# Attention shares turned by one TensorE product a chunk, two elementwise steps moved to GpSimd, all engines in a new order

## The chip, the cores and the metric

One core of one Trainium2 chip runs the kernel. Its engines are TensorE (PE in the profile; its weight loads are PEld), VectorE (DVE), ScalarE (ACT), GpSimd (POOL) and SyncE (SP, which only issues DMAs here). The metric is the device time of one execution in microseconds (us); lower is better.

## The reference

Two blocks of attention-like mixing and feed-forward, each followed by a residual sum and a layer norm over 128 channels, on 8 sequences of 512 tokens:

```python
x = layernorm(x + ssm(x))          # conv, silu, gates, a scan over time, out projection
x = layernorm(x + fp8_linear(x))   # x rounded to fp8 by hand, one 128x128 product, bias
x = layernorm(x + attention(x))    # q, k, v; sim = softmax(-0.5 * |q - k|^2) over the batch axis
x = layernorm(x + rwkv_ffn(x))     # token shift, r = sigmoid(.), k = relu(.)^2, r * (k @ W_v)

# in ssm:  alpha = sigmoid(0.1 * softplus(...));  B_gate = sigmoid(mean(B)), C_gate = sigmoid(mean(C))
gated = (1.0 - alpha) * B_gate * x_conv
_, h = associative_scan(linrec, (clip(alpha, 0.01, 0.99), gated), axis=1)
y = (h * C_gate + D * x_conv) * silu(z)
# in attention:  for every time t, the 8 batch rows attend to one another
sim = softmax(-0.5 * maximum(q2[:, None] + k2[None] - 2 * q @ k.T, 0), axis=1);  out = sim @ v
```

## The kernel before

Channels lie on the 128 partitions. The 4096 tokens are worked on in 8 chunks of 512 columns (64 time steps of 8 sequences); the inner width of the first block is 256, so its tiles are two halves of 512 columns. Every step of the computation is a small function of the chunk number `c`, one set of functions for each engine, and `pipeline` sorts all (place, step, chunk) triples of an engine by place: the numbers behind each name are the order in which that engine issues the steps, written out by hand or by a planner. Nothing reorders them on the chip: an engine whose next step is not ready stands still, even if a later one could go. Semaphores carry the dependencies between engines.

The steps by phase. **First block**: PE projects (`project`, or `convolve_x` with folded weights for chunks 2 to 4), ACT keeps the result and its first tap (`keep_x`, L586 and L587), DVE adds three more taps (`convolve`, L802), ACT makes silu (`conv_silu`). PE makes the step widths (`dt_product`) and the two gate means (`gate_means`); ACT turns the first into decays (`steps` L614, `sigmoids` L629) and the second into gates (`sigmoid_gates`, L622), which SP sends to memory and spreads over the partitions (`keep_gates`, `spread_gates`). A sigmoid is written as tanh here, so the gates enter as (1 + tanh) and the factors of a half sit in the weights. DVE then runs `gate_conv` (L807: one plus b_gate, times xconv), `gate_input` (L814, L816), `scan` (L831), `carry` (L840), `skip` (L847) and `gate_z` (L855), and PE `out_proj`. **Norms**: ACT squares (L637), PE averages (`variance`: for the first `SPREAD[n]` chunks as four products of 128 columns into four strips of partitions, otherwise as one of 512 columns), ACT takes ln and exp (`inv_std`, L648 and L650; for the spread chunks on 128 columns, after which two DMAs spread the row), DVE multiplies (`norm1` to `norm4`). **Second step**: DVE rounds to fp8 (`round_a` to `round_e`), PE `ffn`, DVE `sum2`. **Attention**: PE `queries`, `keys`, `values`, `scores`; DVE `logits`, `row_least`, `normalise`; ACT `softmax_exp`. Then the shares are turned: `turn` makes 16 products of 32x32 into a PSUM bank of its own (bank 7, zeroed once at L735), so that the bank holds for each group of 128 tokens a block-diagonal 128x128 matrix; `keep_turned` (L685) copies all 512 columns to SBUF, and `attend` multiplies. **Last step**: DVE `difference`, `mix_k`, `mix_r`; PE `mix_keys`, `mix_gate`, `mix_values`; ACT `relu_squared` (L689, L691), `gate_sigmoid` (L696); DVE `gate_values` (L950) and `sum4` (L954); PE `centre4`, `var4`; DVE `norm4` (L958); SP `store`.

ACT reads its functions from a table that holds one family at a time. `table(name)` issues a load (L554 for silu, L556 for softplus, L558 for sigmoid and tanh, L560 for ln and exp) only when the family differs from the last one, so the order of ACT's steps decides how many loads there are: 35 in this kernel. PE writes its results to PSUM banks 0 to 6 by the digits of `BANKS`; `take` makes it wait until the bank's last reader is done. All matrix products go through one helper, L294; each float32 product shows as two MATMUL records.

## Time and profile before

| what | us |
|---|---|
| median of 3 runs | 219.58 (219.58 to 220.02) |
| the profiled execution, own time | 219.72 |
| its span in the trace | 217.9 |
| PE busy | 203.8 |
| DVE busy | 189.0 |
| ACT busy | 186.9 |
| POOL busy | 0.2 |

Of the execution's own time 1.82 us lie outside the span. In the page's busy time the ends of matrix products are modelled, so a PE that is busy throughout may still lose a little between products. The chain of work that ended last gives PE 50%, ACT 21% and DVE 21% of the span.

### The profile page before, as it was taken

Reading aid. Unit: us, or ns where it says so; the run is one execution under the profiler, and the core shown is the slowest. Engines: PE = TensorE matmul, PEld = TensorE weight load, DVE = VectorE, ACT = ScalarE, POOL = GpSimd, SP = SyncE. Lnnn points to the kernel's source line nnn. Section 1 sums busy time; section 2 is a strip of 40 time slices with the busy share of each in tenths; the row PEclk is TensorE's granted clock in tenths of the full one; section 3 lists DMA queues with packets and bytes.
Section 4 is the critical chain, followed back from the end, with each engine's and each line's share of the span. In section 5 each row is a group of like instructions: output and inputs, shape, how many; then the busy total and the mean of one; then the engine's idle time right before and its main releaser. Section 6 shows DMA issues by size and latency. Waiting matters only on the chain.

```text
span 217.9 us, 4306 instructions
## 1 busy us (share of the span) xinstructions
PE 203.8 (94%) x1653; PEld 100.6 (46%) x1658; DVE 189.0 (87%) x332; ACT 186.9 (86%) x315; POOL 0.2 (0%) x4
## 2 busy tenths in 40 slices
PE   7999999999999999999899799899999979999981
PEld 7474444444443444333334465546846554443330
DVE  1699999999999999989999999977887687998762
ACT  2558689969989999999989789569989999999984
POOL 0000000000000000000000000000000000000000
PEclk9999999999999999999999999999999999999999
DMA  6930015132003530020052321010212004104253
GB/s 187 363 132 0 3 36 160 34 93 72 0 0 99 153 88 3 0 83 14 3 146 60 89 57 45 3 49 3 64 36 51 33 23 99 52 11 136 75 224 135
DMA packets 16220, 15.86 MB, mean 73 GB/s; under 512 B 1316, under 2 KB 12216, under 8 KB 16200
## 3 DMA queue, kind: packets, MB, share of 16 engines
q1 hardware_dynamic: 15384, 15.25, 22.9%
q10 hardware_dynamic: 816, 0.34, 0.6%
q8 instruction: 13, 0.21, 0.4%
q14 instruction: 7, 0.06, 0.1%
HBM read 13.41 MB, written 2.17 MB: 72 GB/s over the span
## 4 chain that ended last, share of the span: by engine, by line
PE 50%; ACT 21%; DVE 21%; DMA 4%; issue 2%; SPq 0%; ACTq 0%
PE psum L294 50%; ACT L558 3%; ACT silu_z L648 3%; ACT silu_z L650 3%; ACT L560 2%; DVE decay L877 2%; DVE xconv L873 2%; DMA const<-constants 2%; DVE c_gate L885 2%; ACT silu_z L637 2%; DMA silu_z<-norm_rows_kept 2%; ACT xconv L691 2%; DVE xconv L859 2%; DVE state L855 2%; ACT state L696 2%
## 5 line engine op out<-in xcount | busy, mean ns | idle before, releaser
L294 PE MATMUL psum<-xconv,comb 128*128 128x512 f32 x64 | 28.9, 599 | 0.0
L294 PE MATMUL psum<-xT,w_in 128*128 128x512 f32 (+1 forms) x56 | 25.1, 576 | 0.0
L294 PE MATMUL psum<-silu_z,mean_w 128*32 128x128 f32 (+1 forms) x190 | 20.6, 324 | 1.6 <-ACT silu_z L637 1.3
L802 DVE SCALAR_TENSOR_TENSOR state<-xp,vec,state 128x512 f32<-128x512 f32 x30 | 20.2, 744 | 1.2 <-ACT state L587 1.2
L294 PE MATMUL psum<-xT,decay 128*128 128x512 f32 x48 | 21.3, 594 | 0.0
L831 DVE TENSOR_TENSOR_SCAN state<-decay,state 128x1024 f32<-128x1024 f32 x8 | 18.3, 2292 | 0.3
L294 PEld LDWEIGHTS psum<-xconv,comb 128*128 128x128 f32 x64 | 11.8, 190 | 14.2 <-issue 14.2
L294 PE MATMUL psum<-xconv,w 128*128 128x512 f32 x32 | 16.8, 611 | 0.2 <-DVE xconv L939 0.2
L294 PE MATMUL psum<-c_gate,w 128*128 128x512 f32 x32 | 16.5, 617 | 0.5 <-DVE c_gate L890 0.4
L558 ACT ACT_TABLE_LOAD x13 | 16.7, 1283 | 0.2
L648 ACT ACTIVATE silu_z<-psum,eps 128x128 f32<-128x128 f32 (+1 forms) x32 | 15.1, 472 | 1.6 <-PE psum L294 1.3
L294 PE MATMUL psum<-state,w 128*128 128x512 f32 x32 | 15.3, 601 | 0.8 <-ACT decay L614 0.5
L294 PE MATMUL psum<-decay,w 128*128 128x512 bf16 (+1 forms) x35 | 13.9, 486 | 1.4 <-ACT silu_z L648 0.6
L294 PEld LDWEIGHTS psum<-xT,w_in 128*128 128x128 f32 x56 | 9.9, 190 | 10.7 <-issue 10.7
L294 PEld LDWEIGHTS psum<-xT,decay 128*128 128x128 f32 x48 | 9.0, 188 | 11.7 <-issue 11.7
L650 ACT ACTIVATE silu_z<-silu_z 128x128 f32<-128x128 f32 (+1 forms) x32 | 13.4, 420 | 1.0
L294 PEld LDWEIGHTS psum<-silu_z,mean_w 128*32 128x32 f32 (+1 forms) x190 | 6.8, 117 | 15.2 <-issue 7.3
L614 ACT ACTIVATE decay<-psum,vec 128x512 f32<-128x512 f32 x16 | 10.3, 685 | 1.2 <-PE psum L294 1.1
L950 DVE SCALAR_TENSOR_TENSOR state<-state,psum 128x512 f32<-128x512 f32 x8 | 5.5, 687 | 6.6 <-PE psum L294 3.4
L847 DVE SCALAR_TENSOR_TENSOR state<-xconv,four_d,state 128x512 f32<-128x512 f32 x16 | 11.2, 741 | 0.0
L637 ACT ACTIVATE silu_z<-psum 128x512 f32<-128x512 f32 x16 | 9.3, 586 | 1.6 <-PE psum L294 1.5
L586 ACT ACTIVATE xp<-psum 128x512 f32<-128x512 f32 x10 | 6.1, 607 | 5.2 <-PE psum L294 5.1
(121 smaller groups left out, 408.6 us busy)
## 6 DMA issues: line engine op xcount, KB each, us to landing
silu_z<-norm_rows_kept SPq DMA_DIRECT2D x21, 256.0 KB, 3.3
b_gate<-gate_rows_kept SPq DMA_DIRECT2D x8, 256.0 KB, 3.4
c_gate<-gate_rows_kept SPq DMA_DIRECT2D x8, 256.0 KB, 4.0
out_t<-c_gate SPq DMA_DIRECT2D x8, 256.0 KB, 2.1
xT<-x_t SPq DMA_DIRECT2D x1, 1536.0 KB, 9.1
w<-weights SPq DMA_DIRECT2D x1, 576.0 KB, 8.8
w<-weights SPq DMA_DIRECT2D x1, 512.0 KB, 4.8
norm_rows_kept<-silu_z SPq DMA_DIRECT2D x21, 2.0 KB
```

Source lines behind the costliest of these rows:

```text
L294: return nc.tensor.matmul(out, lhs_t, rhs, start=first, stop=last, skip_group_check=open_group)
L558: nc.scalar.preload_act_table(ACT.Sigmoid)
L560: nc.scalar.preload_act_table_set("natural_log_exp_and_others")
L586: nc.scalar.activation(here[:, h, :, HALO:], in_chunk(source), ACT.Copy).then_inc(xp_kept, 1)
L614: nc.scalar.activation(decay[:, c, h, :], psum_of("dt", c, h), ACT.Softplus, bias=vec[:, V_B_DT + h:V_B_DT + h + 1]).then_inc(dt_sum, 1)
L637: nc.scalar.activation(sq[c], source, ACT.Square).then_inc(sq_done[n], 1)
L648: nc.scalar.activation(out, var, ACT.Ln, bias=eps[:, 0:1]).then_inc(var_read[n], 1)
L650: nc.scalar.activation(out, out, ACT.Exp, scale=-0.5).then_inc(rstd_done[n], 1)
L802: stt(out=part, in0=xp[:, at % 2, h, :, tap:tap + SPAN], scalar=vec[:, col:col + 1], in1=part, op0=ALU.mult, op1=ALU.add).then_inc(after, 1)
L831: nc.vector.tensor_tensor_scan(flat, decay[:, c, :, :].rearrange("p h n -> p (h n)"), flat, 0.0, ALU.mult, ALU.subtract).then_inc(scan_don ...
L847: last = stt(out=g, in0=xconv[:, c, h, :], scalar=four_d[:, h:h + 1], in1=g, op0=ALU.mult, op1=ALU.add)
L950: stt(out=y4[c], in0=r[c], scalar=1.0, in1=psum_of("fv", c), op0=ALU.add, op1=ALU.mult).then_inc(rv_done, 1)
```

## The change

**The turn.** `turn` becomes one product of the whole 128x128 share tile with the identity, into a bank of the common ring, which gains an eighth bank. `keep_turned` becomes four copies of 32 partitions and 128 columns into the diagonal blocks of a new SBUF tile `prob_t` (two buffers), which a new DVE step `clear` zeroes once. The score tile's rows are assigned to strips of partitions in another order, so that the blocks land right. The memset of the old turn bank is gone.

**GpSimd.** `gate_conv` and `sum4` become plain tensor-tensor instructions on POOL. For that the one is added to the gates by a second ACT instruction (`Identity`, bias 1) in `sigmoid_gates`, and DVE's `carry` takes a plain product.

**Order.** All numbers of `pipeline`, the digits of `BANKS` and `SPREAD` are new: (4, 6, 6, 5) becomes (5, 6, 6, 6), so one more chunk of the first and of the fourth norm goes the spread way. ACT now has 30 table loads.

```diff
-SPREAD = (4, 6, 6, 5)
+SPREAD = (5, 6, 6, 6)
+        prob_t = sb("prob_t", [P, 2, CHUNK])
-        TURN_BANK = 7
-        RING = 7
+        RING = 8
             def turn(c):
                 pe.wait_ge(prob_done, c + 1)
-                if c == 0:
-                    pe.wait_ge(filled, 2)
-                else:
-                    pe.wait_ge(turned_done, c)
-                for g in range(GROUPS):
-                    for s in range(STRIPS):
-                        cols = slice(g * P + s * STRIP, g * P + (s + 1) * STRIP)
-                        last = mm(bank[TURN_BANK][strip(s), cols], prob[c][strip(s), strip(g)], ident[strip(s), strip(s)],
-                                  True, True, True)
-                last.then_inc(turned_ready, 1)
+                mm(take(("turn", c), turned_done, c + 1)[:, 0:P], prob[c], ident).then_inc(turned_ready, 1)
...
-                nc.scalar.activation(gate_pair[:, c % 2, :], psum_of("gate", c)[:, 0:P], ACT.Tanh, scale=0.5).then_inc(gate_done, 1)
+                nc.scalar.activation(gate_pair[:, c % 2, :], psum_of("gate", c)[:, 0:P], ACT.Tanh, scale=0.5).then_inc(gate_tanh, 1)
+                act.wait_ge(gate_tanh, c + 1)
+                nc.scalar.activation(gate_pair[:, c % 2, :], gate_pair[:, c % 2, :], ACT.Identity, bias=1.0).then_inc(gate_done, 1)
...
             def keep_turned(c):
+                if c == 0:
+                    act.wait_ge(cleared, 1)
+                if c > 1:
+                    act.wait_ge(att_ready, c - 1)
                 act.wait_ge(turned_ready, c + 1)
-                nc.scalar.activation(prob_t[c], bank[TURN_BANK], ACT.Copy).then_inc(turned_done, 1)
+                for g in range(GROUPS):
+                    last = nc.scalar.activation(in_strips(prob_t[strip(g), c % 2, :])[:, :, strip(g)],
+                                                in_groups(psum_of("turn", c)[strip(g), 0:P]), ACT.Copy)
+                last.then_inc(turned_done, 1)
...
-            nc.vector.memset(bank[TURN_BANK], 0.0).then_inc(filled, 1)
+            def clear(_):
+                nc.vector.memset(prob_t[:, :, :], 0.0).then_inc(cleared, 1)
...
-                stt(out=g, in0=c_gate[:, c, :].unsqueeze(1).broadcast_to([P, HALVES, CHUNK]), scalar=1.0, in1=g,
-                    op0=ALU.add, op1=ALU.mult).then_inc(cgated, 1)
+                tt(g, g, c_gate[:, c, :].unsqueeze(1).broadcast_to([P, HALVES, CHUNK]), ALU.mult).then_inc(cgated, 1)
...
+        @block.gpsimd
+        def _(pool):
+            def gate_conv(c):
+                pool.wait_ge(xconv_done, 2 * c + 2)
+                pool.wait_ge(gates_spread[c], 32)
+                nc.gpsimd.tensor_tensor(state[:, c], xconv[:, c], b_gate[:, c % 2, :].unsqueeze(1).broadcast_to([P, HALVES, CHUNK]), ALU.mult
+                   ).then_inc(input_gated, 1)
+
+            def sum4(c):
+                pool.wait_ge(rv_done, c + 1)
+                nc.gpsimd.tensor_tensor(in_chunk(y4[c]), in_chunk(y4[c]), x_chunks[:, c], ALU.add).then_inc(y4_done, 1)
+
+            pipeline((gate_conv, (0, 1, 2, 3, 4, 5, 6, 7)), (sum4, (8, 9, 10, 11, 12, 13, 14, 15)))
```

How the order moved is shown at three places. On DVE at the first scans, before:

```order
L802 SCALAR_TENSOR_TENSOR state<-xp,vec,state 128x512 x12
L807 SCALAR_TENSOR_TENSOR state<-b_gate,xconv 128x1024 x2
L814 SCALAR_TENSOR_TENSOR state<-decay,state 128x1024
L816 TENSOR_SCALAR decay<-decay 128x1024
L828 MEMSET decay 128x16
L831 SCALAR_TENSOR_TENSOR state<-decay,state 128x1024
```

And now, at the same place (L818 is the old L814, L835 the scan, L844 the carry's product, L811 the convolution):

```order
L818 SCALAR_TENSOR_TENSOR state<-decay,state 128x1024
L820 TENSOR_SCALAR decay<-decay 128x1024
L832 MEMSET decay 128x16
L835 SCALAR_TENSOR_TENSOR state<-decay,state 128x1024
L841 COPY carried<-state 128x16
L844 TENSOR_TENSOR state<-state,c_gate 128x1024
```

The two gated inputs that stood ahead of the first scan are gone from DVE; two chunks' convolutions, which were done by then, are now behind it.

On PE around the first turn (`const,xconv`), before:

```order
L294 MATMUL psum<-c_gate,w 128x512
L294 MATMUL psum<-w,c_gate 128x128 x4
L294 MATMUL psum<-const,xconv 32x32 x16
L294 MATMUL psum<-c_gate,w 128x512
L294 MATMUL psum<-decay,half_w 32x128 x4
```

And now:

```order
L294 MATMUL psum<-silu_z,mean_w 32x128 x4
L294 MATMUL psum<-c_gate,w 128x512
L294 MATMUL psum<-const,xconv 128x128
L294 MATMUL psum<-silu_z,mean_w 128x512
L294 MATMUL psum<-c_gate,w 128x512
```

Sixteen small products became one; before, the last chunk's output projection (`state,w`) followed the first turn, and now it lies ahead of it.

On ACT near the end, before (L558 and L560 load tables, L696 is the last gate's tanh, L648 and L650 the ln and exp of a norm):

```order
L558 ACT_TABLE_LOAD
L696 ACTIVATE state<-psum 128x512
L685 ACTIVATE state<-psum 128x512
L560 ACT_TABLE_LOAD
L648 ACTIVATE silu_z<-psum,eps 128x512
L650 ACTIVATE silu_z<-silu_z 128x512
```

And now (L549 and L551 load the same two tables, L703 is the tanh, L696 and L698 are relu and square):

```order
L549 ACT_TABLE_LOAD
L703 ACTIVATE state<-psum 128x512
L636 ACTIVATE silu_z<-state 128x512
L696 ACTIVATE decay<-psum 128x512
L698 ACTIVATE xconv<-decay 128x512
L703 ACTIVATE state<-psum 128x512 x2
```

Three gates' tanh share one load where mostly one or two did; from the first turned copy to the end there are 6 loads, and there were 10.

## Rows read from the trace of the kernel before

**Rows 1.** The page: busy time, and TensorE's granted clock in 40 slices.

```profile
PE 203.8 (94%) x1653; PEld 100.6 (46%) x1658; DVE 189.0 (87%) x332; ACT 186.9 (86%) x315; POOL 0.2 (0%) x4
...
PEclk9999999999999999999999999999999999999999
```

**Rows 2.** Windows: length, busy (count) of PE, PEld, DVE, ACT, POOL, clock, DMA.

```profile
0.00:90.00 90.00, 88.70 (x346) 42.79 (x347) 81.21 (x129) 73.21 (x111) 0.20 (x4) 1.00 0.28 86
90.00:145.00 55.00, 49.98 (x560) 24.44 (x562) 53.30 (x100) 47.19 (x86) 0.00 (x0) 1.00 0.19 54
145.00:217.90 72.90, 65.09 (x753) 33.40 (x751) 54.50 (x105) 66.53 (x120) 0.00 (x0) 0.99 0.23 71
...
96.00:142.00 46.00, 40.98 (x501) 20.73 (x504) 45.29 (x85) 39.81 (x73) 0.00 (x0) 1.00 0.19 53
...
159.00:204.00 45.00, 43.22 (x528) 21.91 (x527) 37.09 (x71) 43.93 (x80) 0.00 (x0) 1.00 0.19 50
```

**Rows 3.** The chain that ended last: start, length, what was waited for.

```profile
5.51 86.27 PE psum L294 x338
...
130.62 2.29 DVE state L831
...
141.79 12.92 PE psum L294 x174
...
158.78 0.70 ACT silu_z L648
...
203.61 0.49 SPq L260
```

**Rows 4.** Instruction groups by line and shape: busy us, mean ns of one | idle.

```profile
L831 DVE TENSOR_TENSOR_SCAN state<-decay,state 128x1024 f32<-128x1024 f32 x8 | 18.3, 2292 | 0.3
...
L294 PE MATMUL psum<-silu_z,mean_w 128*128 128x512 f32 x22 | 11.8, 633 | 0.5 <-ACT silu_z L637 0.2 <-ACT state L696 0.2
...
L807 DVE SCALAR_TENSOR_TENSOR state<-b_gate,xconv 128x1024 f32<-128x1024 f32 x8 | 9.8, 1221 | 0.7 <-DMA c_gate<-gate_rows_kept 0.7
...
L294 PE MATMUL psum<-silu_z,mean_w 128*32 128x128 f32 x168 | 8.9, 284 | 1.1 <-ACT silu_z L637 1.1
...
L294 PE MATMUL psum<-w,c_gate 128*128 128x128 f32 x64 | 8.4, 276 | 0.0
...
L954 DVE TENSOR_TENSOR state<-state,xT 128x512 f32<-128x512 f32 x8 | 5.5, 688 | 0.1
...
L685 ACT ACTIVATE state<-psum 128x512 f32<-128x512 f32 x8 | 4.7, 593 | 0.5 <-PE psum L294 0.5
...
L294 PE MATMUL psum<-const,xconv 32*32 32x32 f32 x256 | 3.6, 194 | 1.4 <-DVE xconv L911 1.4
...
L622 ACT ACTIVATE gate_pair<-psum 128x128 f32<-128x128 f32 x8 | 2.3, 291 | 1.8 <-PE psum L294 1.8
...
L735 DVE MEMSET psum<- 128x512 f32 x1 | 0.5, 485 | 0.1
```

**Rows 5.** Windows of the loads at L558, then at L560: ACT busy (count).

```profile
150.00:217.90 67.90, 6.42 (x5) 0.99 0.25 75
```

**Rows 6.** Instructions in order of time: start, length, engine, idle before.

```profile
26.81 0.29 ACT L622 ACTIVATE gate_pair<-psum 128x128 f32<-128x128 f32 x1
...
39.85 0.57 SPq L242 DMA_DIRECT2D gate_rows_kept<-gate_pair  x1
...
41.51 0.37 SPq L248 DMA_DIRECT2D b_gate<-gate_rows_kept  x1
...
209.40 0.69 DVE L954 TENSOR_TENSOR state<-state,xT 128x512 f32<-128x512 f32 x1
...
210.14 1.13 PE L294 MATMUL psum<-state,const 128*128 128x512 f32 x2 [0.98 <-DVE state L954]
...
211.10 1.98 PE L294 MATMUL psum<-silu_z,mean_w 128*128 128x512 f32 x4
```

**Rows 7.** The page's DMA issues: KB each, us from issue to landing.

```profile
c_gate<-gate_rows_kept SPq DMA_DIRECT2D x8, 256.0 KB, 4.0
```

154 lines of the change are left out of this document (76 added, 78 removed).

## The prediction

> **What bounds the kernel now.** I first read the busy line of the page: PE works in 203.8 of 217.9 us, DVE in 189.0 and ACT in 186.9, and TensorE's clock is granted in full throughout, at the higher of its two levels, 2.4 GHz [rows 1]. So PE is the first bound, and the question is where its 14.1 idle us lie. The windows tell [rows 2]: 1.3 us before 90 us (the start), 5.0 us from 90 to 145 and 7.8 us behind that. Of the last, 4.8 us are the tail behind PE's last product, which ends at 211.10 + 1.98 = 213.1 [rows 6], so 3.0 us are waits in the last stretch. The chain of waits says who makes PE wait [rows 3]: PE itself is the chain from 5.5 to 91.8 us and again from 141.8 to 158.8; between them DVE leads (45.3 of 46 us busy from 96 to 142, where PE loses 5.0 us [rows 2]); from 158.8 to 203.6 the chain is ACT's (43.9 of 45 busy), though PE loses only 1.8 us there. Three engines are thus close to each other, and whatever is saved on one is worth only the idle time that it removes on PE.
>
> **The turn.** The 256 small records of the old turn keep PE for 3.6 us. The new one has 16 records of 128 columns; 64 such records of another step take 8.4 us, 0.131 each, so 16 take 2.1 [rows 4]. PE gains 1.5 us. On ACT the one copy of 512 columns, 0.593 us, becomes four of 128 columns on 32 partitions. At worst each costs what a 128x128 read of PSUM costs on all partitions, 0.291 (L622): 1.16 for the four, 0.57 more a chunk, 4.6 us in all; at best they take no longer than the old one together. I take the worst, as the column count sets the time in the rows that I have. The zeroing of `prob_t`, 1024 columns, is priced by the old memset of 512 (0.485): about 1 us of DVE, once, in the time in which DVE waits for the first projections, so nothing on the path; without that cover it would cost its 1 us at the front of the taps.
>
> **Wide and spread norms.** Two chunks go the spread way. On PE a wide variance costs two records of 11.8 / 22 = 0.54, 1.07 us; a spread one eight of 8.9 / 168 = 0.053, 0.42 [rows 4]. PE gains 2 x 0.65 = 1.3 us. ACT gains about as much on ln and exp; each adds two DMAs of which one is 256 KB, on queues with room.
>
> **Table loads.** ACT has 5 loads fewer. One is 1.28 us, as five take 6.42 [rows 5], so 6.4 us go. Of the 10 loads behind 150 us (five of each kind [rows 5]), 6 remain from the first turned copy on: 5.1 us are saved just where ACT leads. But all eight copies of the turn lie there too and put 4.6 us back. The added `Identity` costs ACT 8 x about 0.29 = 2.4 us ahead of 90 us, where ACT is busy for 73.2 of 90 [rows 2]. In all ACT stays at about 187 - 6.4 - 1.3 + 4.6 + 2.4 = 186 us. ACT's stretch keeps its length, and I leave PE's 3.0 us of late idle as they are.
>
> **Two steps off DVE.** `gate_conv` takes 9.8 us of DVE and `sum4` 5.5 [rows 4]. With the 1 us for the memset DVE falls from 189.0 to about 174.7. The plain product in `carry` is priced like the old form, since it has the same two inputs and as many columns. If DVE runs at its old speed beside POOL, its stretch no longer holds PE back, and the 5.0 us of idle there go: 9.8 us less ahead of 142 us is twice what is needed. What is late next is PE's own work.
>
> On POOL nothing comparable runs in this trace. The bounds for one gated input of 1024 columns are the same work on DVE, 1.22 us, and the scan, 2.29, the slowest pass over as many columns [rows 4]; I take 2.29, as a second engine with its own issue is unlikely to be quicker than DVE's slowest. Eight of them are 18.3 us of POOL, spread over some 80 us, so POOL itself has room. Does anyone wait for one? Gate values of chunk 0 left ACT at 26.81 + 0.29 = 27.1 us before [rows 6]. Now `gate_means(0)` and the tanh stand ahead of the folded convolutions and behind chunk 5's projection, at 18 to 19 us by the durations of the same steps. From there: 1.7 us until the spreading is issued (39.85 to 41.51 for a later chunk), 0.4 for the first of its two issues [rows 6], 4.0 until the second has landed [rows 7], 2.3 on POOL, which is 27 to 28 us. DVE comes to `gate_input(0)` only after the late weights, near 28. So the new path fits, with less than 1 us to spare; a POOL instruction of 3 us would show as a wait of DVE at each of the first chunks. For `sum4`, half as wide, the bounds are 0.69 and 1.15. Only the last chunk's lies on the path: DVE's sum at 209.40 releases PE at 210.14 [rows 6], and POOL's makes that 0.5 later.
>
> The Trainium skill (GPSIMD Engine Reference, section 3) gives a tensor-tensor add of 2048 float32 columns 4497 ns on GpSimd. As an estimate by that page a gated input would take 2.2 us, which would leave the sum as it is.
>
> **Other edits.** The eighth bank takes away waits of PE for a reader, of which the rows show none as large as the phase waits above; nothing is booked for it. New waits of ACT (`folds_ready`, `conv_ready`, `att_ready`) are on events long past at their places; behind `keep_turned(c)` would queue the norms of the attention, but `attend(c-2)` is two turns old.
>
> **The sum.** PE's work: 203.8 - 1.5 - 1.3 = 201.0. Start 1.3, tail 4.8, late idle 3.0, POOL's slower last sum 0.5: span 210.6. With the 1.8 us outside the span (219.72 - 217.9) this is **212.4 us**. The profiled execution lies 0.14 above the median, which I neglect. If no idle were left in the middle and POOL cost nothing at the end, it would be 208.9; if the order gave back nothing of the 8.0 us in the middle, 217.4.
>
> **Rival 1: GpSimd and DVE stand in each other's way; slower than before.** No row of this trace shows the two at work together, so nothing here excludes it. In the first 142 us most of DVE's work is of a kind that reads two tiles from SBUF, as `gate_conv` on POOL does. If DVE stands for the whole of each POOL instruction, it loses 8 x 2.29 = 18.3 us for 9.8 saved, a net 8.5. At worst all of it reaches PE on top of the idle of before: 201.0 + 1.3 + 4.8 + 8.0 + 8.5 + 0.5 = 224.1, or 225.9 us in time. If the new order absorbs half of it, 221.7. I price this case at **222 us**. `sum4` runs where DVE has 18 us of room (54.5 of 72.9 [rows 2]) and decides nothing. The point from which it decides: if DVE stands 1.22 us an instruction, as long as the work took on it, we are at 217.4; the remaining 2.3 us to the old time are used up at 1.22 + 2.3 / 8 = 1.5 us an instruction. For it speaks that DVE has no slack in which to stand (81.2 of 90 and 53.3 of 55 us [rows 2]); against it, that DVE, ACT and PE run side by side in these rows with hardly any spread in their durations, so that engines at work together are no cause for delay by themselves.
>
> The Trainium skill (SBUF, "Who interferes with whom") states that a DVE instruction with two SBUF inputs contends with a GpSimd instruction that reads SBUF, and that the one that starts first holds the shared ports for its whole length while the other blocks. By that rule this rival comes true in full: 222 us and not 212.4. No run here shows it yet.
>
> **Rival 2: DVE's time is freed, but the other engines don't use it.** Then PE's 8.0 us in the middle stay, for instance because the new order lets PE wait for silu behind ACT's table loads while the first chunks are worked on: ACT is 39.8 of 46 us busy in DVE's own stretch [rows 2] and has as much to do as before. Only PE's 2.8 us are saved, less POOL's 0.5: **217.4 us**. For it speaks how close ACT is to the bound; against it, that I find PE's first waits covered when I lay out the start of the new order with the durations of these rows (`gates(1)` wanted at 20.1 us and its input ready at 19.8; `gates(2)` at 32.5 and 32.7).
>
> **How the numbers follow.** The forecast has 0.47, rival 1 0.27, rival 2 0.20, and 0.06 is left for a time below 209. A measurement of this kernel can tell about 0.2% from no change. Forecast, the better case and nearly all of rival 2 are faster by more than that; the edge between rivals 1 and 2 gives the middle: faster 0.71, same 0.04, slower 0.25. The range reaches from 209.0, PE without idle in the middle, to 222.5, over the middle of rival 1; some 2 in 10 lie outside, mostly above.
>
> **What would show it.** The turn: 16 records on PE for about 2.1 us and 32 copies on ACT of about 0.29. The loads: 30, 6 of them late. POOL: 8 instructions near 2.3 us and 8 near 1.15. The forecast is right if the scan and the two-input steps of DVE keep their mean (2292 ns for the scan) and PE's idle between 90 and 145 us falls under 1 us. Rival 1 shows as a longer mean of DVE's two-input groups, or as idle of DVE that ends with POOL, and DVE busy or blocked for over 197 us. Rival 2 shows as old durations and new PE waits for ACT. The prediction fails if POOL's instructions are longer than 3 us, if the four copies cost over 0.4 us each, or if PE waits early for silu.

## The result and the profile after

| | before | changed |
|---|---|---|
| median, us (runs) | 219.80 (4, 219.58 to 220.34) | 232.39 (4, 232.11 to 232.65) |
| profiled execution, own time | 219.72 | 232.63 |
| its span | 217.9 | 230.5 |
| PE, DVE, ACT, POOL busy | 203.8, 189.0, 186.9, 0.2 | 205.8, 195.4, 185.8, 34.0 |

The ratio is 1.0569, with a 95% interval of 1.0542 to 1.0596: the change costs 12.6 us. The forecast was 212.4 us and faster, so the direction was wrong, and the time lies above the range, whose top was 222.5.

The page of the changed kernel, to set beside [rows 1] and [rows 3]: busy time, PE and granted clock in 40 slices, the chain by engine.

```profile
PE 205.8 (89%) x1430; PEld 102.3 (44%) x1430; DVE 195.4 (85%) x316; ACT 185.8 (81%) x342; POOL 34.0 (15%) x20
...
PE   7999999999999989549876898999996999999971
...
PEclk9999999999999999967979999999997999999998
...
DVE 44%; ACT 23%; PE 17%; issue 11%; DMA 2%; POOL 1%; POOLq 1%; ACTq 0%; DVEq 0%
```

DVE was to fall to 174.7 us and rose to 195.4. In the chain, half of which was PE's, DVE now has the largest share, 44%. Windows of the changed kernel (columns as in [rows 2]):

```profile
0.00:90.00 90.00, 87.73 (x352) 42.23 (x352) 81.86 (x110) 75.66 (x118) 22.66 (x12) 1.00 0.29 89
90.00:145.00 55.00, 43.67 (x312) 18.95 (x311) 53.98 (x92) 36.15 (x67) 0.00 (x0) 0.91 0.13 40
145.00:230.50 85.50, 74.43 (x772) 41.09 (x768) 59.56 (x116) 73.98 (x159) 11.35 (x8) 0.97 0.23 72
100.00:110.00 10.00, 8.96 (x29) 3.87 (x30) 9.78 (x13) 2.88 (x4) 0.00 (x0) 0.68 0.00 0
```

Three things are to be seen. Up to 90 us DVE is as busy as before, although the gate products, 9.8 us of its work in all, went to POOL. From 90 to 145 us PE idles 11.3 us where it idled 5.0, and ACT does 36.2 us of work where it did 47.2, while DVE is busy for 54.0 of the 55 us. And POOL does nothing in that stretch. So this hole isn't POOL's directly, and the first experiment below shows that most of it (10.0 us) is there without POOL too.

The groups behind this (line, engine, operation, shapes, count | busy us, mean ns of one | idle):

```profile
L984 POOL TENSOR_TENSOR state<-xconv,b_gate 128x1024 f32<-128x1024 f32 x8 | 22.5, 2807 | 62.9 <-DMA c_gate<-gate_rows_kept 62.9
L835 DVE TENSOR_TENSOR_SCAN state<-decay,state 128x1024 f32<-128x1024 f32 x8 | 18.3, 2292 | 0.3
L850 DVE SCALAR_TENSOR_TENSOR state<-xconv,four_d,state 128x512 f32<-128x512 f32 x16 | 15.4, 1001 | 0.0
L858 DVE TENSOR_TENSOR state<-state,silu_z 128x1024 f32<-128x1024 f32 x8 | 11.8, 1483 | 0.0
L989 POOL TENSOR_TENSOR state<-state,xT 128x512 f32<-128x512 f32 x8 | 11.3, 1418 | 125.5 <-DVE state L953 125.5
L820 DVE TENSOR_SCALAR decay<-decay 128x1024 f32<-128x1024 f32 x8 | 9.7, 1214 | 0.3
L294 PE MATMUL psum<-silu_z,mean_w 128*128 128x512 f32 x18 | 9.3, 609 | 0.7 <-ACT silu_z L636 0.7
L690 ACT ACTIVATE prob_t<-psum 32x128 f32<-32x128 f32 x32 | 8.5, 265 | 1.3 <-PE psum L294 1.0
L294 PE MATMUL psum<-const,xconv 128*128 128x128 f32 x16 | 4.0, 340 | 0.1
L841 DVE COPY carried<-state 128x16 f32<-128x16 f32 x8 | 3.3, 418 | 0.1
```

The scan keeps its mean, which the prediction had named, together with that of the two-input steps, as the sign of an undisturbed DVE. Those others don't. The same lines in a run of this kernel with both steps back on DVE (the first experiment below; L825 there is L820 here, L855 is L850, L863 is L858, L846 is L841):

```profile
L855 DVE SCALAR_TENSOR_TENSOR state<-xconv,four_d,state 128x512 f32<-128x512 f32 x16 | 11.2, 743 | 0.0
L863 DVE TENSOR_TENSOR state<-state,silu_z 128x1024 f32<-128x1024 f32 x8 | 9.6, 1216 | 0.0
L825 DVE TENSOR_SCALAR decay<-decay 128x1024 f32<-128x1024 f32 x8 | 5.5, 694 | 0.3
L846 DVE COPY carried<-state 128x16 f32<-128x16 f32 x8 | 1.4, 172 | 0.1
```

So the clip in L820 takes 1214 ns on the mean instead of 694. The timeline of the changed kernel shows where that comes from (start, length, engine):

```profile
24.52 2.37 POOL L984 TENSOR_TENSOR state<-xconv,b_gate 128x1024 f32<-128x1024 f32 x1 [24.08 <-DMA c_gate<-gate_rows_kept]
...
25.44 1.48 DVE L789 TENSOR_SCALAR row_sum<-row_sum 128x4 f32<-128x4 f32 x1
...
30.19 2.34 POOL L984 TENSOR_TENSOR state<-xconv,b_gate 128x1024 f32<-128x1024 f32 x1 [3.30 <-DMA c_gate<-gate_rows_kept]
30.25 2.83 DVE L820 TENSOR_SCALAR decay<-decay 128x1024 f32<-128x1024 f32 x1
...
53.04 2.29 DVE L835 TENSOR_TENSOR_SCAN state<-decay,state 128x1024 f32<-128x1024 f32 x1
53.59 3.88 POOL L984 TENSOR_TENSOR state<-xconv,b_gate 128x1024 f32<-128x1024 f32 x1 [9.17 <-DMA c_gate<-gate_rows_kept]
55.25 3.44 DVE L850 SCALAR_TENSOR_TENSOR state<-xconv,four_d,state 128x512 f32<-128x512 f32 x2
```

An instruction of 128 x 4 numbers, started at 25.44, ends at 26.92, just behind POOL's at 26.89. The clip of 30.25 takes 2.83 us where it needs 0.69 alone, and ends at 33.08, 0.55 us behind POOL's instruction, which ends at 32.53. At 53.59 it is the other way round: a scan was running until 55.33, and POOL's 3.88 us are the 1.74 until then and 2.14 more; the two halves of L850 issued behind the scan then take 3.44 instead of 1.41. So whoever started first went on, and the other stood.

How much is it in all? In the run with both steps on DVE this engine is busy for 191.1 us, of which the two steps are 8 x 1.22 + 8 x 0.69 = 15.3; without them 175.8. In the changed kernel it is busy for 195.4, so by this difference 19.6 us of its busy time is standing, for 33.8 us of POOL's. DVE lost more than it was relieved of.

### The profile page after: what moved, and what is told of

Read it like the earlier page. It is cut to its first block, busy times and chain, and to the rows that moved or that the text cites. A ratio compares the mean times of both kernels' runs of the same rounds, so it can differ in the third digit from the quotient of the medians.

```text
span 230.5 us, 3907 instructions
## 1 busy us (share of the span) xinstructions
PE 205.8 (89%) x1430; PEld 102.3 (44%) x1430; DVE 195.4 (85%) x316; ACT 185.8 (81%) x342; POOL 34.0 (15%) x20
## 4 chain that ended last, share of the span: by engine, by line
DVE 44%; ACT 23%; PE 17%; issue 11%; DMA 2%; POOL 1%; POOLq 1%; ACTq 0%; DVEq 0%
PE psum L294 17%; DVE state L811 7%; DVE state L835 6%; DVE state L850 5%; DVE state L858 4%; DVE state L818 4%; ACT silu_z L636 4%; DVE decay L820 3%; ACT prob_t L690 3%; ACT silu_z L647 2%; ACT silu_z L649 2%; DMA const<-constants 2%; ACT state L664 1%; DVE carried L841 1%; ACT decay L670 1%
## 5 line engine op out<-in xcount | busy, mean ns | idle before, releaser
L984 POOL TENSOR_TENSOR state<-xconv,b_gate 128x1024 f32<-128x1024 f32 x8 | 22.5, 2807 | 62.9 <-DMA c_gate<-gate_rows_kept 62.9
L989 POOL TENSOR_TENSOR state<-state,xT 128x512 f32<-128x512 f32 x8 | 11.3, 1418 | 125.5 <-DVE state L953 125.5
L294 PE MATMUL psum<-silu_z,mean_w 128*32 128x128 f32 (+1 forms) x202 | 19.4, 323 | 7.9 <-ACT silu_z L636 7.8
L294 PE MATMUL psum<-state,w 128*128 128x512 f32 x32 | 18.9, 720 | 6.2 <-DVE state L858 5.5
L811 DVE SCALAR_TENSOR_TENSOR state<-xp,vec,state 128x512 f32<-128x512 f32 x30 | 22.4, 812 | 0.4 <-ACT state L580 0.4
L636 ACT ACTIVATE silu_z<-psum 128x512 f32<-128x512 f32 x16 | 9.3, 590 | 14.2 <-PE psum L294 14.2
L835 DVE TENSOR_TENSOR_SCAN state<-decay,state 128x1024 f32<-128x1024 f32 x8 | 18.3, 2292 | 0.3
L647 ACT ACTIVATE silu_z<-psum,eps 128x128 f32<-128x128 f32 (+1 forms) x32 | 14.4, 452 | 3.0 <-PE psum L294 2.9
L294 PE MATMUL psum<-xconv,w 128*128 128x512 f32 x32 | 16.1, 606 | 0.7 <-ACT xconv L698 0.7
L294 PEld LDWEIGHTS psum<-xT,w_in 128*128 128x128 f32 x56 | 10.2, 193 | 12.2 <-issue 11.3
L850 DVE SCALAR_TENSOR_TENSOR state<-xconv,four_d,state 128x512 f32<-128x512 f32 x16 | 15.4, 1001 | 0.0
L919 DVE SCALAR_TENSOR_TENSOR state<-psum,centred_bias,c_gate 128x512 f32<-128x512 f32 x8 | 6.0, 750 | 10.1 <-PE psum L294 9.9
L649 ACT ACTIVATE silu_z<-silu_z 128x128 f32<-128x128 f32 (+1 forms) x32 | 12.8, 400 | 1.0
```

Of the source, the lines that this page charges most:

```text
L294: return nc.tensor.matmul(out, lhs_t, rhs, start=first, stop=last, skip_group_check=open_group)
L636: nc.scalar.activation(sq[c], source, ACT.Square).then_inc(sq_done[n], 1)
L647: nc.scalar.activation(out, var, ACT.Ln, bias=eps[:, 0:1]).then_inc(var_read[n], 1)
L649: nc.scalar.activation(out, out, ACT.Exp, scale=-0.5).then_inc(rstd_done[n], 1)
L811: stt(out=part, in0=xp[:, at % 2, h, :, tap:tap + SPAN], scalar=vec[:, col:col + 1], in1=part, op0=ALU.mult, op1=ALU.add).then_inc(after, 1)
L835: nc.vector.tensor_tensor_scan(flat, decay[:, c, :, :].rearrange("p h n -> p (h n)"), flat, 0.0, ALU.mult, ALU.subtract).then_inc(scan_don ...
```

## The experiments

**The two steps back on DVE, and one at a time.** All else is the changed kernel. The first of the three edits, cut; each `gate_conv` stands just ahead of its `gate_input` and each `sum4` just behind its `gate_values`:

```diff
+            def gate_conv(c):
+                dve.wait_ge(gates_spread[c], 32)
+                tt(state[:, c], xconv[:, c], b_gate[:, c % 2, :].unsqueeze(1).broadcast_to([P, HALVES, CHUNK]), ALU.mult
+                   ).then_inc(input_gated, 1)
...
+            def sum4(c):
+                dve.wait_ge(rv_done, c + 1)
+                tt(in_chunk(y4[c]), in_chunk(y4[c]), x_chunks[:, c], ALU.add).then_inc(y4_done, 1)
...
-        @block.gpsimd
...
```

> The changed kernel with gate_conv and sum4 back on DVE as plain tensor-tensor steps, each gate_conv just ahead of its gate_input and each sum4 just behind its gate_values; order, turn and loads as changed. Theory 1 (the ports): DVE's two-input and fast steps stand while a POOL instruction runs, which cost DVE some 19 us for 15.3 us of work taken off it, and that is the whole loss. Then DVE's groups fall back to their old means (L850 1001 to 741 ns, L820 1214 to 694) and the time to 217 to 220 us. Theory 2 (the order): the new order holds PE up behind DVE between 90 and 130 us whatever POOL does. Then the means fall back too, but the time stays at 225 to 229 us, with PE still waiting over 8 us there.

> The changed kernel with only gate_conv back on DVE (ahead of its gate_input); sum4 stays on POOL. With both back the time was 225.7, with both on POOL 232.4. If the gated inputs carry the ports' cost, as their place in DVE's full stretch says, this run is near 226 to 227.5 us; if sum4's longer path to the centring product matters as much, 228 to 230.

> The changed kernel with only sum4 back on DVE (behind its gate_values); gate_conv stays on POOL. Complement of the run before: 230.5 to 232 us if the gated inputs carry the cost, 228 to 230 if sum4 carries half.

| kernel | us | ratio to before, 95% |
|---|---|---|
| both on DVE | 225.71 | 1.0266 (1.0201 to 1.0330) |
| both on DVE, once more, in a later comparison | 226.74 | 1.0322 (1.0295 to 1.0349) |
| only the gate product on DVE | 228.51 | 1.0377 (1.0317 to 1.0438) |
| only the last sum on DVE | 230.71 | 1.0496 (1.0473 to 1.0519) |

POOL costs 232.39 - 225.71 = 6.7 us (5.7 by the second run), more of it through the gate product than through the last sum. Taken off last, they are worth 232.39 - 228.51 = 3.9 us and 1.7; put on alone, 5.0 and 2.8. The split is rough, as the run with the gate product on DVE scatters from 226.04 to 229.14 us. But without POOL the kernel is still 6 us slower than before: there is a second cause.

Where POOL's share arises, a norm's product on PE shows, in the changed kernel and then with both steps on DVE:

```profile
116.60 0.63 PE L294 MATMUL psum<-silu_z,mean_w 128*32 128x128 f32 x8 [2.41 <-ACT silu_z L636]
```
```profile
111.66 0.66 PE L294 MATMUL psum<-silu_z,mean_w 128*32 128x128 f32 x8 [3.15 <-ACT silu_z L636]
```

By there 4.9 of the 8.0 us between the two spans (230.5 and 222.5) have come up, all behind POOL's gate products.

**The move to POOL alone, in the old order.** Two functions moved, the `Identity` added, `carry` a plain product, nothing else of the change.

```diff
+                act.wait_ge(gate_tanh, c + 1)
+                nc.scalar.activation(gate_pair[:, c % 2, :], gate_pair[:, c % 2, :], ACT.Identity, bias=1.0).then_inc(gate_done, 1)
-                     (sum4, (150, 160, 175, 179, 190, 194, 201, 204)),
...
+            pipeline((gate_conv, (0, 1, 2, 3, 4, 5, 6, 7)), (sum4, (8, 9, 10, 11, 12, 13, 14, 15)))
```

> The kernel before with only the move to GpSimd: gate_conv and sum4 as POOL instructions, the second ACT step for the gates, the plain product in carry; order, SPREAD and turn of before. Theory 1: DVE's steps stretch by about 2.3 us for each gated input, 16 to 20 us in all, and the time rises to 223 to 228 us. Theory 2: the move by itself is harmless or helps; 214 to 220 us.

Measured: 230.27 us, 1.0462 (1.0409 to 1.0514). DVE is busy for 193.3 us with 15.3 less to do. The move costs about 10 us in an order that wasn't made for it. By the count used above, DVE stands for 19.5 us of this, and it waits once for POOL's product, for 2.9 us. To tell POOL from the rest of the move, the same edit with both steps left on DVE:

> The kernel before with only what prepares the move to POOL: the second ACT step that adds one to the gates (8 x about 0.3 us ahead of 100 us, where ACT has idle time), and gate_conv and carry as plain products, still on DVE. If the 4.8 us that the new order seemed to cost come from this added step, the time is 222 us or more; if they come from the order, 219.5 to 220.5.

Measured: 220.04 us, 1.0007 (0.9995 to 1.0019). The added ACT instruction and the plain product cost nothing, so the whole 10 us are POOL's, by DVE's standing and by the waits for POOL's results together.

**What in a POOL instruction disturbs.** The kernel before, with eight extra instructions on POOL that nobody waits for: once a product of a constant tile with itself into a spare tile, once a memset of it.

```diff
+        spare = sb("spare", [P, HALVES * CHUNK])
...
+                pool.wait_ge(xconv_done, 2 * c + 2)
+                nc.gpsimd.tensor_tensor(spare[:, :], w[:, 0:W_CENTRED], w[:, 0:W_CENTRED], ALU.mult)
```
```diff
+                nc.gpsimd.memset(spare[:, :], 0.0).then_inc(spare_done, 1)
```

> The kernel before, with nothing moved, and eight more POOL instructions that nobody waits for: a tensor-tensor product of 128x1024 elements of two constant tiles in SBUF into a spare tile, one behind each chunk's second silu. Theory 1 (DVE stands while POOL reads): DVE's two-input steps stretch by up to 2.3 us each time, DVE's busy time rises by 12 to 18 us, and the time to 230 to 238 us. Theory 2 (POOL's work costs only through waits for its result): no change, 219 to 221 us.

> The same with POOL instructions that only write: a memset of the same 128x1024 spare tile at the same eight places. Theory 1 with the stand due to reads: 219 to 221 us, no group of DVE longer than in the kernel before. Theory 1 with a stand at any use of SBUF by POOL: DVE's groups stretch as with the reads, in proportion to the memsets' length. Theory 2: 219 to 221 us.

Measured: 230.43 us, 1.0484 (1.0459 to 1.0509), with the product, and 219.91 us, 1.0001 (0.9984 to 1.0017), with the memset. Groups of the first (L816 is DVE's gated input, L809 its gate product, L833 the scan):

```profile
L991 POOL TENSOR_TENSOR spare<-w 128x1024 f32<-128x1024 f32 x8 | 22.7, 2844 | 47.8 <-ACT xconv L606 27.8 <-ACT xconv L610 19.2
L833 DVE TENSOR_TENSOR_SCAN state<-decay,state 128x1024 f32<-128x1024 f32 x8 | 19.8, 2473 | 0.3
L816 DVE SCALAR_TENSOR_TENSOR state<-decay,state 128x1024 f32<-128x1024 f32 x8 | 11.4, 1420 | 0.2 <-ACT decay L631 0.2
L809 DVE SCALAR_TENSOR_TENSOR state<-b_gate,xconv 128x1024 f32<-128x1024 f32 x8 | 11.4, 1430 | 0.0
```

and of the second:

```profile
L833 DVE TENSOR_TENSOR_SCAN state<-decay,state 128x1024 f32<-128x1024 f32 x8 | 18.3, 2293 | 0.3
L816 DVE SCALAR_TENSOR_TENSOR state<-decay,state 128x1024 f32<-128x1024 f32 x8 | 9.7, 1213 | 0.8 <-ACT decay L631 0.8
L809 DVE SCALAR_TENSOR_TENSOR state<-b_gate,xconv 128x1024 f32<-128x1024 f32 x8 | 9.7, 1216 | 0.0
L991 POOL MEMSET spare<- 128x1024 f32 x8 | 7.9, 986 | 58.4 <-ACT xconv L606 36.2 <-ACT xconv L610 21.9
```

Nothing depends on the product, no data of it is shared with DVE, and yet DVE's busy time rises by 11.9 us and the kernel loses 10.6. So neither POOL's semaphores nor a wait for its result is needed. In that run the scan's mean rose too, from 2293 to 2473 ns, so the scan is not exempt: in the changed kernel it was only never the one that came second.

The memsets leave the means of the two-input steps where they were (1213, 1216 and 2293 ns), and the time. But they are not without effect. The fourth of them, and a copy of DVE beside it:

```profile
43.56 1.23 POOL L991 MEMSET spare<- 128x1024 f32 x1 [18.25 <-ACT xconv L606]
...
43.81 1.00 DVE L839 COPY carried<-state 128x16 f32<-128x16 f32 x1
```

The copy takes 1.00 us instead of 0.17 and ends with the memset, and the memset takes 1.23 instead of 0.95, as it started beside DVE's clip. A tensor-scalar instruction of 128 x 4 numbers took 0.40 us instead of 0.17 in the same way. Beside other memsets the gated input kept its 1.22 us, the product of `carry` its 1.23 and the scan its 2.29. So two kinds are to be told apart: steps of DVE with two inputs stood only beside a POOL instruction that reads, and copies and tensor-scalar steps stood beside one that only writes as well. The memsets also run for a third of the time, 7.9 us against 22.7. At the product's rate of 11.9 / 22.7 they would have cost DVE some 4 us; its busy time rose by 0.8.

The Trainium skill (SBUF — State Buffer, "Who interferes with whom") lets a DVE instruction with two SBUF inputs contend with GpSimd instructions that read SBUF but not with those that only write it, and counts copies and tensor-scalar instructions in their two-port modes among those that contend. The runs agree: L850 and L858 are of the first kind, L820, L789 and L841 of the second, and beside the memsets the first kind kept its durations while the copy went from 0.17 to 1.00 us. In which mode an instruction ran, no view shows.

**The dose.** The changed kernel with each gate product issued twice on POOL.

```diff
+                nc.gpsimd.tensor_tensor(state[:, c], xconv[:, c], b_gate[:, c % 2, :].unsqueeze(1).broadcast_to([P, HALVES, CHUNK]), ALU.mult
+                   ).then_inc(gate_once, 1)
+                pool.wait_ge(gate_once, c + 1)
```

> The changed kernel with each gate_conv issued twice on POOL (the second writes the same values), the second behind the end of the first. Theory 1: DVE stands for the doubled time; its busy time grows by another 14 to 18 us and the time to 243 to 250 us. Theory 2: only the 2.4 us of added latency matter, where DVE waits for the gated input; DVE's busy time stays near 195 us and the time under 238 us.

Measured: 249.49 us, 1.1328 (1.1258 to 1.1397), POOL 57.2 us busy and DVE 212.2. Another 23.2 us of POOL added 16.8 us to DVE and 17.1 to the time: in this kernel that standing comes out about one to one.

**The new turn alone, in the old order** (with the old bank 7 and the old ring), and the same with only the first of the four copies, which leaves out three of the four diagonal blocks, so that its attention is wrong. The second against the first:

```diff
-                for g in range(GROUPS):
+                for g in range(1):
                     last = nc.scalar.activation(in_strips(prob_t[strip(g), c % 2, :])[:, :, strip(g)],
```

> The kernel before with only the new turn: one 128x128 product a chunk, four copies of 32 partitions into a zeroed tile; order, SPREAD and everything else of before. PE's work falls by about 1.5 us, ACT's rises by 8 x (4 x 0.265 - 0.593) = 3.7 us in the stretch that ACT leads. Both theories: 219 to 223 us; nearer 219 if PE is the bound there, nearer 223 if ACT is.

> The kernel before with the new turn, of whose four copies a chunk only the first is made (the other three diagonal blocks are left out, so the attention is wrong for them). The new turn with all four took 224.4 us beside 220.2 for the kernel before. If ACT's three added copies a chunk are the cause, 8 x 3 x 0.265 = 6.4 us leave ACT's stretch and the time falls to 217 to 219 us, a little under the kernel before. If something else in the new turn costs (the wait on the single product, the latency from product to copy), it stays above 221.

Measured: 224.37 us, 1.0188 (1.0139 to 1.0236), with four copies, and 218.15 us, 0.9921 (0.9892 to 0.9951), with one. Windows behind 145 us, four copies and then one (columns as in [rows 2]), and the group of the copies in the first:

```profile
145.00:223.00 78.00, 66.02 (x571) 33.29 (x569) 55.00 (x105) 70.42 (x141) 0.00 (x0) 0.98 0.21 66
```
```profile
145.00:216.50 71.50, 63.89 (x573) 32.85 (x571) 54.89 (x107) 64.63 (x121) 0.00 (x0) 0.99 0.22 72
```
```profile
L685 ACT ACTIVATE prob_t<-psum 32x128 f32<-32x128 f32 x32 | 8.5, 265 | 0.8 <-PE psum L296 0.5
```

Against [rows 2] the four copies add 3.9 us to ACT behind 145 us (66.5 to 70.4), and the span grows by 5.1. Four copies of 128 columns on 32 partitions take 4 x 0.265 = 1.06 us where one of 512 columns on 128 partitions took 0.593 [rows 4]: fewer partitions buy next to nothing. With one copy left the turn is good for 1.6 us, in which PE's single product and ACT's 2.5 us less of work (184.4 for 186.9) come together.

**Taking the copy off ACT.** The old turn, with its one copy of 512 columns on DVE, a little behind `normalise`.

```diff
-                nc.scalar.activation(prob_t[c], bank[TURN_BANK], ACT.Copy).then_inc(turned_done, 1)
+                nc.vector.tensor_copy(prob_t[c], bank[TURN_BANK]).then_inc(turned_done, 1)
+                     (keep_turned, (109.5, 118.5, 125.5, 135.5, 149.5, 161.5, 168.5, 174.5)),
```

> The kernel before with its old turn, whose copy of 512 columns goes from ACT to DVE, at a place a little behind the shares' normalisation. If ACT's late stretch is what the new turn lengthened, then shortening it by 8 x 0.49 us, with DVE 18 us idle there, gives 215 to 219 us. If ACT's stretch is not a bound, or DVE's place makes others wait, 220 to 223 us.

Measured: 226.41 us, 1.0313 (1.0271 to 1.0355). ACT is 2.5 us less busy, but it now waits 6.1 us for DVE's rows of logits, and DVE 6.3 us for ACT. I read this as the copy's doing: it stands in DVE's queue ahead of steps that ACT wants. No other place for it was tried.

**The new order without POOL and without the further copies.** The first experiment with one of the four copies; three diagonal blocks are left out here too.

> The changed kernel with both steps back on DVE and, of the four copies of each turned tile, only the first (three diagonal blocks are left out, so the attention is wrong for them). In the old order leaving out the three took the time from 224.4 to 218.2. If the new order is as good as the old one once POOL and the copies are out of it, this run is at 217 to 220 us like that one; if the new order itself costs (PE idle for 10 of 55 us from 90 to 145 in the run with both on DVE), the time stays at 221 to 225.

Measured: 222.99 us, 1.0155 (1.0135 to 1.0176). Beside 218.15 for the old order with one copy, the new order (with its eight banks, its `SPREAD` and the `Identity`, which alone cost nothing) costs 4.8 us, although it has five table loads less and two wide norms less: ACT is 5.2 us less busy (179.2 against 184.4) and PE 1.7. Windows of this kernel:

```profile
0.00:90.00 90.00, 88.47 (x352) 43.10 (x352) 80.32 (x125) 76.37 (x119) 0.20 (x4) 1.00 0.29 89
90.00:145.00 55.00, 45.10 (x405) 20.46 (x403) 53.90 (x95) 39.48 (x75) 0.00 (x0) 0.97 0.14 44
```

Beside [rows 2]: DVE is full in both orders, but PE does 4.9 us less and ACT 7.7 us less in the middle. What they don't do there they do behind 145 us.

**Is it the first norm?** In the new order DVE finishes the last chunk's scan before the first norm, and ACT stands for that norm. Two edits of the kernel with both steps on DVE: the norm and rounding of chunk 0 (and the norm of chunk 1) ahead of the last scan on DVE, and with it `ffn(0)` ahead of `out_proj(6)` on PE, for which two bank numbers change places. The diffs are cut.

```diff
-                     (norm1, (46, 49, 60, 66, 68, 69, 81, 98)), (round_a, (48, 53, 63, 71, 77, 82, 90, 100)),
+                     (norm1, (40.1, 40.2, 60, 66, 68, 69, 81, 98)), (round_a, (42.2, 53, 63, 71, 77, 82, 90, 100)),
...
```
```diff
-                     (var1, (33, 36, 41, 42, 45, 48, 51, 54)), (ffn, (47, 50, 56, 62, 65, 67, 72, 81)),
+                     (var1, (33, 36, 41, 42, 45, 48, 51, 54)), (ffn, (45.5, 50, 56, 62, 65, 67, 72, 81)),
```

> The changed kernel with all of its elementwise work on DVE (225.7 us in an earlier run) and one more edit: on DVE the first norm of chunks 0 and 1 and the rounding of chunk 0 are issued ahead of the last chunk's scan instead of behind it. In the kernel without this edit ACT stands 7.8 us for that norm (102.6 to 110.4 us) and DVE works without a gap. Theory (the new order costs time because it finishes all eight scans before the first norm): ACT's wait falls under 3 us, the squares and norms of the later chunks start some 5 us earlier, and the time falls by 1 to 4 us, to 222 to 224.7 us. Rival (DVE's total work ahead of the attention is what sets the time, and in which order it does it is nothing): ACT's wait shrinks, but as much comes up behind the last chunk's output, and the time stays at 225 to 226.5 us.

> The same edit on DVE, and on TensorE the second step's product of chunk 0 (ffn) ahead of the output product of chunk 6, as it would otherwise stand behind it. Theory: with both engines let through, 221 to 224 us, at least 0.3 us below the run with the edit on DVE alone. Rival: 225 to 226.5 us; if out_proj(6), now held by the rounding of chunk 0, is late for its norm, up to 228 us.

> The changed kernel with all of its elementwise work on DVE once more, for a time on the same chip as the two runs with the norm ahead: 225 to 226.5 us by both theories.

Measured: 226.74 us for the kernel as it was, 227.57 with the edit on DVE (1.0365, 1.0344 to 1.0387), 225.39 with that on PE too (1.0254, 1.0232 to 1.0276). The longest waits of ACT in the kernel as it was and in the one with both edits:

```profile
110.35 0.72 ACT L659 ACTIVATE xconv<-xconv,inv_scale 128x512 f32<-128x512 f32 x1 [7.83 <-DVE xconv L867]
```
```profile
111.82 0.60 ACT L636 ACTIVATE silu_z<-psum 128x512 f32<-128x512 f32 x1 [8.11 <-PE psum L294]
```

The wait for the norm is gone, and 8.1 us for the output product of chunk 5 stand in its place, at the same time. The time falls by 226.74 - 225.39 = 1.3 us where PE is let through too. But the kernel as it was had taken 224.55 and 224.86 us in two of its first four runs, less than any of these. The section on the lowered clock shows where that scatter comes from; a gain from the first norm's place is not shown. The last edit of the order turned to that product: the last chunk's gated input, scan and carry were put on DVE behind the output steps of chunks 5 and 6.

```diff
-                     (scan, (9, 14, 17, 24, 30, 34, 39, 44)), (carry, (10, 15, 19, 25, 31, 36, 42, 51)),
+                     (scan, (9, 14, 17, 24, 30, 34, 39, 54.5)), (carry, (10, 15, 19, 25, 31, 36, 42, 58.5)),
```

> All elementwise work on DVE, the first norm, rounding and ffn product ahead as before (225.4 us), and now the last chunk's scan on DVE (gated input, scan, carry, 6 us of work) behind the output steps of chunks 5 and 6 and the norm of chunk 1, as the old order had the last scan late. TensorE, which stood 4.4 and 2.8 us for the output steps of those chunks between 98 and 112 us, gets them some 5 us earlier. Theory (DVE has no gap from 90 to 145 us and what counts is whether it first does what feeds TensorE and ScalarE): TensorE's idle in that stretch falls from 10 to 6 or 7 us, and the time to 221 to 224 us. Rival (the new order's cost lies elsewhere, or the last chunk then is late by as much): 225 to 227 us.

Measured: 227.60 us, 1.0341 (1.0324 to 1.0358), slower than without the edit. On PE and on ACT:

```profile
104.86 1.98 PE L294 MATMUL psum<-state,w 128*128 128x512 f32 x4 [2.00 <-DVE state L863]
...
120.08 0.66 PE L294 MATMUL psum<-silu_z,mean_w 128*32 128x128 f32 x8 [7.07 <-ACT silu_z L636]
```
```profile
119.40 0.63 ACT L636 ACTIVATE silu_z<-c_gate 128x512 f32<-128x512 f32 x1 [6.61 <-DVE c_gate L893]
```

PE's wait of 4.4 us for chunk 5's output fell to 2.0, as meant, and one of 7.1 us came up 15 us later, for a sum that DVE now does behind the scan. My theory of the one place falls: in these runs a hole of 7 to 8 us walks from one place to the next as single steps are moved.

**One more chunk of the first norm the spread way**, in the old order, where the new one has it too. I had put the fifth chunk's two DMAs behind those of chunk 0's second norm.

```diff
-SPREAD = (4, 6, 6, 5)
+SPREAD = (5, 6, 6, 5)
-            pipeline((keep_rstd1, (11, 16, 18, 20, None, None, None, None)),
+            pipeline((keep_rstd1, (11, 16, 18, 20, 25.2, None, None, None)),
```

> The kernel before with only SPREAD's first number at 5: chunk 4's first norm goes the spread way, with its two DMAs issued ahead of those of the second norm's chunk 1. PE's work falls by 0.65 us and ACT's by 0.63 by the prediction's term; the path to norm1(4) grows by about 4 us of DMA. If that is covered, 219.0 to 219.7 us; if DVE waits for it, 220 to 222.

Measured: 228.39 us, 1.0372 (1.0345 to 1.0399). DVE waits 6.3 us once for the DMA of a norm row, and PE then 6.6 us for DVE. I take that for the price of my place in SP's queue and not of the spread, as in the new order DVE has no such wait for the fifth chunk's norm; no run has another place in the old order. So a step worth 0.65 us on PE can cost 8.

**The lowered clock.** From 100 to 110 us the changed kernel had a granted clock of 0.68, behind PE's wait of 5.5 us for `out_proj(3)`'s input. The run takes the output's bank ahead of that wait and issues six products of 512 columns (12 records) in it, whose result nobody reads.

```diff
+                bare = take(("out", c), x1_done, c + 1)
+                if c == 3:
+                    for _ in range(6):
+                        mm(bare, centre, w[:, 0:CHUNK])
```

> The changed kernel with six idle products of 128x512 float32 (of constants, into the bank that the next product overwrites), issued ahead of the wait of out_proj for chunk 3, where PE stood for 5.5 us and the granted clock of the next 10 us was 0.68. If PE's idle time is what lowered the clock, it stays at 1.00 there and the products behind keep 0.45 us each. If the lowered clock lies on the path, the time falls by 1 to 3 us from 232.4; if DVE alone is the path there, as the chain of waits says, it stays within 0.5.

Measured: 232.01 us (231.41 to 232.79), against 232.39. The same window of that run:

```profile
100.00:110.00 10.00, 9.04 (x35) 3.44 (x33) 9.78 (x14) 4.32 (x8) 0.00 (x0) 1.00 0.00 0
```

The clock stays in full there and the next four records (two products) take 1.98 us instead of 3.78, but nobody was waiting for them: the time stays within 0.4 us. In this one place the lowered clock is a sign of the hole and costs next to nothing.

It is not so everywhere. The kernel with both steps on DVE was profiled twice, and the two traces differ most behind one wait of 2.13 us (0.9 us had come up before it, at a lowered clock from 112 us on). First the window from 170 to 180 us and two places of PE in the first experiment (224.55 us), then the same in the later comparison (226.49 us):

```profile
170.00:180.00 10.00, 10.00 (x143) 7.25 (x138) 7.35 (x17) 9.39 (x24) 0.00 (x0) 1.00 0.09 29
...
169.86 0.42 PE L294 MATMUL psum<-silu_z,mean_w 128*32 128x128 f32 x8 [2.13 <-ACT silu_z L636]
...
175.38 1.02 PE L294 MATMUL psum<-xconv,w 128*128 128x512 f32 x2
```
```profile
170.00:180.00 10.00, 9.24 (x60) 6.88 (x60) 5.43 (x15) 8.82 (x24) 0.00 (x0) 0.83 0.08 26
...
170.76 0.43 PE L294 MATMUL psum<-silu_z,mean_w 128*32 128x128 f32 x8 [2.13 <-ACT silu_z L636]
...
177.95 1.02 PE L294 MATMUL psum<-xconv,w 128*128 128x512 f32 x2
```

The same records take 5.5 us at a clock of 1.00 and 7.2 at 0.83, PE is busy for 201.7 and 203.6 us in all, and the spans are 222.5 and 224.1. Of the eight runs of this kernel the two with a mean granted clock of 0.987 and 0.988 took 224.55 and 224.86 us, and the six with 0.970 to 0.983 took 226.44 to 227.51. So one and the same kernel varies by 2 us with the clock that PE is granted behind its waits. The changed kernel's trace has the clock at 0.83 in the same stretch, with and without the six products; of the four runs with them, the two at 0.992 and 0.997 took 231.4 us and the two at 0.983 and 0.985 took 232.6 and 232.8. Of its loss 1 to 2 us may thus be the clock's. Why the same wait lowered the clock in one run and not in the other stays open.

## Why the prediction was wrong, point by point

The 12.6 us, on one way through the runs: the new turn with one copy, -1.6; the new order, +4.8; the three further copies a chunk, +2.7 to 3.8 (222.99 to 225.71 or 226.74); POOL, +5.7 to 6.7. Along such a way the sum comes out by itself, and the shares hold for this way only: in the old order POOL costs 10.1 and the turn with its four copies 4.2 over the kernel before in that comparison (220.21), 14.2 together if they add. Beside those the new order would be a gain of 1.6 us; its 4.8 are a loss measured without POOL and the further copies.

1. **"If DVE runs at its old speed beside POOL" is the step that failed first.** The prediction gave that 0.47 on the ground that DVE, ACT and PE don't disturb each other in the rows. They don't, but POOL does, and no row of before had POOL at work. Rival 1 had the mechanism, with 18.3 us of standing for the gate products. Measured were 19.6 for both steps; with the gate products alone on POOL 15.8 (197.1 us of DVE, less 191.1 - 9.8), for 22.7 us of POOL. Against a rule that named this very case I had set that no row showed it, and the absence of a row speaks for nothing.
2. **"`sum4` decides nothing" was wrong.** It was excused by DVE's 18 us of room behind 145 us. Its move costs 1.7 to 2.8 us: DVE stands for 4.0 us (189.6, less 191.1 - 5.5), and PE's mean product waits for POOL (2.3 us, and its weight load 5.2).
3. **"ACT's stretch keeps its length" was wrong.** The size of the copies was right: 0.265 us each for 0.29, 3.8 us in all for 4.6. The loads fell to 30 as booked, and ACT is 185.8 us busy for 186 forecast. But the sum of ACT's busy time was the wrong ledger: loads saved and copies added don't cancel unless they lie in the same waits. The copies lie between two products of PE in the attention. The three further ones cost 2.7 to 3.8 us in the new order, of which up to 2 may be the clock's, and 6.2 in the old. No run has the saved loads by themselves; the new order as a whole has 5.2 us less of ACT and is no faster for it.
4. **"The 5.0 us of idle there go" was wrong.** They became 10.0 with both steps on DVE and 11.3 with POOL. Rival 2 allowed for idle that stays, but not for more of it, and looked for it in early waits for silu. The hole opened elsewhere, between 95 and 122 us, at the output products and the first norms.
5. **The turn on PE was mis-sized.** The 16 records take 3.5 us without POOL and 4.0 with it, not 2.1. I took the mean of 64 records that follow one another, 0.131 us of busy time each; pairs that stand alone take 0.22 us each. PE gained 0.1 us by its own records, so the 1.6 us of the run with one copy are likely ACT's for the most part, which is 2.5 us less busy there; no run separates the two.
6. **Two norms the spread way** were sized rightly: 11.8 + 8.9 = 20.7 us on PE before, 9.3 + 10.0 = 19.3 now, 1.4 for 1.3. What they are worth in time no run shows by itself.
7. **PE's work was 205.8 us and not 201.0.** The sum took the clock of before, in full throughout, for granted. With the longer waits it fell: the 32 records of the output product (`state,w`) took 18.9 us where they had taken 15.3, and the mean granted clock of the run was 0.968. With both steps on DVE PE was busy for 201.7 us at 0.988. How much of it lies on the path, only the stretch from 170 to 180 us shows.
8. **Right** were POOL's own speed, 2.34 to 2.37 us undisturbed for 2.29, though two of the eight products took over 3 us behind DVE's scan (3.33 and 3.88); the path of the gates (product of chunk 0 done at 26.9 us, DVE wants it at 29.0, no wait); and the `Identity` hidden on ACT.
9. **Rival 1's price, 222 us, was too low** since it kept everything else of the forecast: the turn's gain, the norms, ACT's length. Its own worst sum was 225.9. The rest came from steps that I had counted as settled. The sum's 208.9 also needs a word: it leaves out the 3.0 us of late idle too, not only that of the middle; with the middle's alone and POOL free at the end it would be 211.9.

What stays open: which part of the new order costs the 4.8 us. Neither the first norm's place nor the last scan's was shown to hold any of them; the eight banks and `SPREAD` were not tried by themselves. That DVE is full in the middle in both orders, but in the new one feeds PE and ACT later, is what the windows show; why moving single steps doesn't mend it wasn't settled. No run here with the whole computation beats the kernel before.

## What to carry to other kernels

Work moved to GpSimd is not free for VectorE, even when no data is shared: count each reading GpSimd instruction as time in which VectorE may stand, and move only what costs VectorE at least as long. Work that GpSimd does by writing alone left VectorE's two-input steps alone here, but held up a copy and a tensor-scalar step. When three engines are close to one another, a sum of busy times says little; ask of each saved or added instruction whether it lies in a wait, since here 5 us less of ACT went with a slower kernel and 4 us more with one up to 6 us slower. Look at the granted clock before two runs a per cent apart are called different: here the same kernel took 224.6 or 226.5 us with it. And price a short run of products by rows of equally short runs, not by the mean of a long one.

## What the runs showed that I had not expected

- The smallest instruction stands as long as the largest: a DVE instruction of 128 x 4 numbers took 1.48 us, one of 128 x 16 took 2.15, each until POOL's was done.
- It works both ways: POOL's product took 3.88 us instead of 2.34 when a scan had started 0.55 us earlier.
- Eight memsets of 128 x 1024 on POOL, 0.99 us each, left the time (1.0001) and every two-input step of DVE as they were, and yet a copy of 128 x 16 numbers stood 0.8 us for one of them.
- A copy of 32 partitions costs ACT 0.265 us for 128 columns, hardly less than the tanh of 128 columns on all 128 partitions at 0.291 [rows 4].
- Four of PE's records of 512 columns took 3.78 us instead of 1.98 behind a wait of 5.5 us, with a granted clock of 0.68 from 100 to 110 us, and the time was the same with the clock in full there; in the kernel with both steps on DVE a stretch of PE's records took 7.2 us instead of 5.5 at 0.83, and that one did lengthen the run. The same wait of 2.13 us stood ahead of it in the run that kept its clock.
